# Retention with value and output weights multiplied ahead, and the score product as the last product

### What does this kernel compute?

```python
v = x @ Wv * (1.0 - DECAY)
k = jax.nn.sigmoid(x @ Wk + bk)
q = jax.nn.sigmoid(x @ Wq + bq)
# blocks of 128 tokens
a = jnp.einsum('bntd,bnsd->bnts', q, k) * decays
y = jnp.einsum('bnts,bnsv->bntv', a, v)
kv_blk = jnp.einsum('bntd,bntv->bndv', k, v * decays[T_BLK - 1, :, None])
kv2 = jnp.concatenate([jnp.zeros_like(kv_blk[:, :1]), kv_blk[:, :-1]], axis=1)
kv = jnp.einsum('nm,bmdv->bndv', block_decays, kv2)
y2 = jnp.einsum('bntd,bndv->bntv', q, kv) * decays[:, :1]
y = (y + y2).reshape(B, T, Dv)
return y @ Wo                      # added to x by the caller; x is layer-normed on entry
```

### What was edited?

The product of the value and output weights is formed once on the chip, from four transposes, four float32 matmuls and one copy, and is then split in the place of the two. The values are then already those of the output, the score product takes the scores as stationary operand and gives rows of tokens, and its result is added to x. Two banks hold the result (7 and 5). The mix's split and the output projection are gone, and so is the use of `a0xh` for y, so the next sequence's moments wait for the transposes that read `a0xh` and no longer for the update of x.

```diff
-W_SPLIT = {k: i + 1 for i, k in enumerate(("q", "k", "v", "o", "w1", "w2"))}
+W_SPLIT = {k: i + 1 for i, k in enumerate(("q", "k", "vo", "w1", "w2"))}
...
+            def retention_weights():          # TensorE
+                yield 46.0
+                q.wait_ge("w_dmac", 16)
+                q.wait_ge("w_dma2", 176)
+                v = bank(7)
+                for k in range(2):
+                    for m in range(2):
+                        ins = tr(v[:, m * D + k * P:m * D + (k + 1) * P], raw0["v"][:, k * D + m * P:k * D + (m + 1) * P])
+                ins.then_inc(s["w_vT"])
+                banks.after(7, "w_vc", 1)
+                yield 47.5
+                q.wait_ge("w_vc", 1)
+                v = bank(6)
+                for k in range(2):
+                    for m in range(2):
+                        ins = e.matmul(v[:, k * D:(k + 1) * D], wvT[:, m * D + k * P:m * D + (k + 1) * P], raw0["o"][:, m * D:(m + 1) * D],
+                                       start=m == 0, stop=m == 1)
+                ins.then_inc(s["w_vo"])
+                banks.after(6, "w_sl", W_SPLIT["vo"])
...
-            def a0_mix(b):
-                ...
-                for c in range(2):
-                    bk = 7 - 2 * c
-                    cs = slice(c * P, (c + 1) * P)
-                    for kb in range(NT):
-                        yield S + 24.0 + 4.0 * c + 0.9 * kb
-                        ...
-                        ins = three(v[:, kb * P:T], vv[:, 0, kb, cs], vv[:, 1, kb, cs], am[:, 0, o:o + w], am[:, 1, o:o + w], kb == 0, kb == NT - 1)
-                    ins.then_inc(s["a0_y"])
-                    banks.after(bk, "a0_yl", 2 * b + c + 1)
...
             def a0_out(b):
                 S = at_a0(b)
+                vv, am = a0["v"], a0["a"]
                 for tp in range(2):
-                    yield S + 36.0 + 1.4 * tp
-                    q.wait_ge("a0_yl", 2 * b + 2)
-                    v = bank(4 + 2 * tp)
+                    bk = 7 - 2 * tp
                     for i in range(2):
-                        ts = qrows(2 * tp + i)
-                        for k in range(2):
-                            ins = three(v[:, i * D:(i + 1) * D], yT[:, 0, k, ts], yT[:, 1, k, ts], w0["o"][0][:, k, :], w0["o"][1][:, k, :], k == 0, k == 1)
+                        t = 2 * tp + i
+                        for kb in range(t + 1):
+                            if kb in (0, 2):
+                                yield S + 24.0 + 2.4 * t + 0.4 * kb
+                            g, _, o, _ = a0_columns(kb)
+                            q.wait_ge("a0_vl", 2 * b + kb // 2 + 1)
+                            q.wait_ge("a0_al", 3 * b + g + 1)
+                            if i == 0 and kb == 0:
+                                v = bank(bk)
+                            ts = slice(o + (t - kb) * P, o + (t - kb + 1) * P)
+                            ins = three(v[:, i * D:(i + 1) * D], am[:, 0, ts], am[:, 1, ts], vv[:, 0, kb, :], vv[:, 1, kb, :], kb == 0, kb == t)
                     ins.then_inc(s["a0_o"])
-                    banks.after(4 + 2 * tp, "a0_xu", 4 * b + 2 * tp + 2)
+                    banks.after(bk, "a0_xu", 4 * b + 2 * tp + 2)
...
             def a0_moments(b):                # ScalarE; a0_front likewise
...
-                q.wait_ge("a0_xu", 4 * b)
+                q.wait_ge("a0_xT", 2 * b)
...
-            def a0_mix(b):                    # ScalarE
-                S = at_a0(b)
-                for c in range(2):
-                    yield S + 28.0 + 4.0 * c
-                    q.wait_ge("a0_y", 2 * b + c + 1)
-                    e.activation(yT[:, 0, c, :], psum[:, 7 - 2 * c, :], ACT.Copy, scale=YS / (AS * VS)).then_inc(s["a0_yh"])
...
-            def a0_mix(b):                    # VectorE
-                S = at_a0(b)
-                for c in range(2):
-                    yield S + 29.0 + 4.0 * c
-                    q.wait_ge("a0_yh", 2 * b + c + 1)
-                    e.scalar_tensor_tensor(yT[:, 1, c, :], psum[:, 7 - 2 * c, :], YS / (AS * VS), yT[:, 0, c, :],
-                                           ALU.mult, ALU.subtract).then_inc(s["a0_yl"])
...
             def a0_update(b):
...
-                    yield S + 37.0 + 1.4 * tp
+                    yield S + 29.0 + 5.0 * tp
...
-                        e.scalar_tensor_tensor(x, psum[:, 4 + 2 * tp, i * D:(i + 1) * D], cst[:, C_OUT:C_OUT + 1], x, ALU.mult, ALU.add).then_inc(s["a0_xu"])
+                        e.scalar_tensor_tensor(x, psum[:, 7 - 2 * tp, i * D:(i + 1) * D], cst[:, C_OUT:C_OUT + 1], x, ALU.mult, ALU.add).then_inc(s["a0_xu"])
```

More of the change, by code:

```diff
@@ L19 @@
 WS, XS, HS = 64.0, 64.0, 16.0
-QS, AS, VS, YS = 1024.0, 16.0, 256.0, 4.0
+QS, AS, VS = 1024.0, 16.0, 1024.0
+WVO = 512.0
 SLS, VA = 16.0, 16.0
@@ L144, in shape_constants @@
     c[:, C_MASK:C_MASK + (NT + 1) * P] = np.concatenate([far[0]] + far, 1)
-    c[:, C_OUT] = DECAY ** i / (YS * WS)
+    c[:, C_OUT] = DECAY ** i / (AS * VS)
     c = c.astype(np.float32)
@@ L516, in build @@
                 "dve", "w_dmac", "w_dmag", "w_dmau", "w_dmat", "w_dmad", "w_dma2", "w_dma3", "w_qy", "w_qr", "w_q", "w_sq", "w_pw", "w_se", "w_T", "w_h", "w_l", "w_b",
-                "w_sh", "w_sl", "w_k", "w_g",
+                "w_sh", "w_sl", "w_k", "w_g", "w_vT", "w_vc", "w_vo",
                 "xin0", "xin1", "xin2", "xin3", "out",
@@ L576, in build @@
               "gap": sb("f0gap", [P, 704], f32, stA)}
-        w0 = {n: [sb(f"a0w{n}{m}", [P, 2, D], f16, stB) for m in "hl"] for n in "qkvo"}
+        w0 = {n: [sb(f"a0w{n}{m}", [P, 2, D], f16, stB) for m in "hl"] for n in ("q", "k", "vo")}
         bias0 = sb("a0b", [P, 2, 2], f32, stB)
@@ L593, in build @@
                    "kT": sb("a0kT", [P, 2, 2, T], f16, stB), "v": sb("a0v", [P, 2, NT, D], f16, stB), "a": sb("a0a", [P, 2, 10 * P], f16, stB)})
-        yT = a0["xh"][:, :, :].rearrange("p t d -> p (t d)").bitcast(f16).rearrange("p (m c t) -> p m c t", m=2, c=2)
         stB.close()
@@ L616, in build @@
         raw0 = {"q": a0["af"][:, 0, :], "k": a0["af"][:, 1, :], "v": a0["kf"][:, 0, :], "o": a0["qf"][:, 0, :]}
+        wvT = a0["kf"][:, 1, :]
         raw_se, raw_w1, raw_w2 = wslot[:, 0:8 * D], wslot[:, 8 * D:8 * D + 2 * HID], wide[:, 2048:4096]
@@ L653, in raw_split @@
                 return raw_w2.rearrange("p (j d) -> p j d", d=D), [w[:, :, :] for w in w2]
-            return raw0[key].rearrange("p (k n) -> p k n", k=2), [w[:, :, :] for w in w0[key]]
+            src = psum[:, 6, :] if key == "vo" else raw0[key]
+            return src.rearrange("p (k n) -> p k n", k=2), [w[:, :, :] for w in w0[key]]
         def sync(e, q, banks):
@@ L889, in a0_front @@
                     yield S + 6.5 + 1.5 * g
-                    q.wait_ge("w_sl", W_SPLIT["o"])
+                    q.wait_ge("w_sl", W_SPLIT["vo"])
                     i, c = divmod(g, 2)
@@ L909, in a0_values @@
                         for k in range(2):
-                            ins = three(v[:, i * D:(i + 1) * D], xT_(ns, k, 0), xT_(ns, k, 1), w0["v"][0][:, k, :], w0["v"][1][:, k, :], k == 0, k == 1)
+                            ins = three(v[:, i * D:(i + 1) * D], xT_(ns, k, 0), xT_(ns, k, 1), w0["vo"][0][:, k, :], w0["vo"][1][:, k, :], k == 0, k == 1)
                     ins.then_inc(s["a0_v"])
@@ L931, in a0_scores, with a0_out @@
                     banks.after(bk, "a0_af", 3 * b + g + 1)
-            def a0_mix(b):
+            def a0_out(b):
                 S = at_a0(b)
                 vv, am = a0["v"], a0["a"]
-                for c in range(2):
-                    bk = 7 - 2 * c
-                    cs = slice(c * P, (c + 1) * P)
-                    for kb in range(NT):
-                        yield S + 24.0 + 4.0 * c + 0.9 * kb
[L941 to L945, removed]
-                        ins = three(v[:, kb * P:T], vv[:, 0, kb, cs], vv[:, 1, kb, cs], am[:, 0, o:o + w], am[:, 1, o:o + w], kb == 0, kb == NT - 1)
-                    ins.then_inc(s["a0_y"])
-                    banks.after(bk, "a0_yl", 2 * b + c + 1)
@@ L950, in a0_out @@
-            def a0_out(b):
-                S = at_a0(b)
                 for tp in range(2):
-                    yield S + 36.0 + 1.4 * tp
-                    q.wait_ge("a0_yl", 2 * b + 2)
-                    v = bank(4 + 2 * tp)
+                    bk = 7 - 2 * tp
                     for i in range(2):
-                        ts = qrows(2 * tp + i)
-                        for k in range(2):
-                            ins = three(v[:, i * D:(i + 1) * D], yT[:, 0, k, ts], yT[:, 1, k, ts], w0["o"][0][:, k, :], w0["o"][1][:, k, :], k == 0, k == 1)
+                        t = 2 * tp + i
[9 more added lines that the diff above has]
+                            ins = three(v[:, i * D:(i + 1) * D], am[:, 0, ts], am[:, 1, ts], vv[:, 0, kb, :], vv[:, 1, kb, :], kb == 0, kb == t)
@@ L1258, in f1_combine @@
                     banks.after(bk, "f1_xu", 4 * j + 2 * tp + 2)
-            return [weights(),
```

(25 more changed lines are left out.)

### What does the profiler show before the change?

One profiled execution on the slowest core, in us unless ns is written; L12 is line 12 of the kernel. 1 busy time (PEld: TensorE's weight loads), 2 busy tenths in 40 slices (PEclk: granted clock), 3 DMA queues, 4 the chain that ended last, 5 costly groups with the idle time before them and its releaser, 6 DMA issues.

```text
span 2581.7 us, 54517 instructions
## 1 busy us (share of the span) xinstructions
PE 2337.3 (91%) x22748; PEld 1779.9 (69%) x22748; DVE 1892.3 (73%) x3201; ACT 1681.8 (65%) x2940; POOL 880.3 (34%) x631
## 2 busy tenths in 40 slices
PE   2889989888999998999898989989898989999999
PEld 2556666666777776777676767667676768777788
DVE  8788889997896887777878777668777774542631
ACT  4476666555757684776757575757767586675666
POOL 1222122212413221363536344453626264132122
PEclk9899999998999998999999999999999999999999
DMA  5000000000000000000000000000000000000000
GB/s 177 19 1 1 1 1 1 1 1 1 1 1 1 1 1 26 2 18 10 14 14 14 14 4 24 2 26 2 14 22 14 22 2 10 9 1 9 9 10 9
DMA packets 34981, 33.08 MB, mean 13 GB/s; under 512 B 7664, under 2 KB 34096, under 8 KB 34736
## 3 DMA queue, kind: packets, MB, share of 16 engines
q1 hardware_dynamic: 34736, 29.60, 3.5%
HBM read 12.54 MB, written 4.19 MB: 6 GB/s over the span
## 4 chain that ended last, share of the span: by engine, by line
PE 67%; DVE 18%; ACT 7%; issue 4%; POOL 2%; SPq 1%; DMA 1%; DVEq 0%; ACTq 0%
PE psum L747 17%; PE psum L749 16%; PE psum L748 16%; PE psum L753 6%; PE psum L1174 2%; PE psum L1176 2%; PE psum L1025 2%; PE psum L1175 2%; PE psum L1078 2%; DVE a1pr L1939 1%; PE psum L1055 1%; ACT a1PT L1481 1%; DVE a1nm L1916 1%; POOL a1pr L2177 1%; SPq L722 1%
## 5 line engine op out<-in xcount | busy, mean ns | idle before, releaser
L2190 POOL TENSOR_TENSOR f1hT<-f1g,f1hT 128x512 f16<-128x512 f32 x256 | 306.6, 1202 | 641.3 <-ACT f1hT L1584 640.5
L2177 POOL TENSOR_TENSOR a1pr<-a1PT,a1pr 128x1024 f16<-128x1024 f32 (+1 forms) x176 | 360.7, 2051 | 293.4 <-DVE a1pr L1939 293.3
L747 PE MATMUL psum<-f1sl,f1w1h 128*128 128x256 f16 x1024 | 285.1, 278 | 9.8 <-ACT f1g L1579 7.7
L747 PE MATMUL psum<-f1w2h,f1hT 128*128 128x256 f16 x1024 | 281.4, 275 | 6.1 <-issue 3.9
L748 PE MATMUL psum<-f1sl,f1w1h 128*128 128x256 f16 x1024 | 284.6, 278 | 0.0
L749 PE MATMUL psum<-f1sl,f1w1l 128*128 128x256 f16 x1024 | 284.3, 278 | 0.0
L748 PE MATMUL psum<-f1w2l,f1hT 128*128 128x256 f16 x1024 | 280.5, 274 | 0.0
L749 PE MATMUL psum<-f1w2h,f1hT 128*128 128x256 f16 x1024 | 280.4, 274 | 0.0
L1916 DVE TENSOR_REDUCE a1nm<-psum 128x2 f32<-128x768 f32 (+3 forms) x176 | 197.9, 1124 | 59.5 <-PE psum L1005 58.4
L1939 DVE CAST a1pr<-a1PT 128x1024 f16<-128x1024 f32 (+1 forms) x176 | 173.6, 988 | 77.6 <-ACT a1PT L1481 64.0
L2166 POOL TENSOR_TENSOR f0h<-f0Y,f0sc 128x704 f32<-128x704 f32 x64 | 91.4, 1428 | 326.4 <-DVE f0Y L1786 326.3
(11 more groups left out here) (344 smaller groups left out, 6904.1 us busy)
## 6 DMA issues: line engine op xcount, KB each, us to landing
a1Q<-a1st SPq DMA_DIRECT2D x96, 64.0 KB, 2.6
a1K<-a1st SPq DMA_DIRECT2D x96, 64.0 KB, 2.6
x<-in_L_attn_x SPq DMA_DIRECT2D x8, 512.0 KB, 8.0
out<-x SPq DMA_DIRECT2D x8, 512.0 KB, 3.0
wslot<-in_L_ffn_w SPq DMA_DIRECT2D x1, 1024.0 KB, 8.7
wraw<-in_L_ffn_w SPq DMA_DIRECT2D x1, 1024.0 KB, 5.9
wslot<-in_L_ffn_slot_embeds SPq DMA_DIRECT2D x1, 1024.0 KB, 8.2
a1Q<-a1mr SPq DMA_DIRECT2D x64, 4.0 KB, 1.7
```

What stands on the lines that cost most here:

```text
L747: e.matmul(out, lh, rh, start=start, stop=False)
L2177: e.tensor_tensor(a1["pr"][:, i % 2, 1, :, 0:w], a1["PT"][:, i % 2, :, 0:w], a1["pr"][:, i % 2, 0, :, 0:w], ALU.subtract).then_inc(s["a1_pl"])
L2190: e.tensor_tensor(hT1[:, c % 2, 1, 2 * hp:2 * hp + 2, :], gg[:, hp % 2, :, :], hT1[:, c % 2, 0, 2 * hp:2 * hp + 2, :], ALU.subtract).then_ ...
```

### How long did it take before?

| what | value |
|---|---|
| median of 3 runs | 2584.41 us (2579.6 to 2589.17) |
| the profiled execution, its span | 2581.7 us |
| TensorE (PE) busy | 2337.3 us, 91% |
| weight loads (PEld) busy | 1779.9 us, 69% |
| VectorE (DVE) busy | 1892.3 us, 73% |
| ScalarE (ACT) busy | 1681.8 us, 65% |
| GpSimd (POOL) busy | 880.3 us, 34% |
| chain that ended last | PE 67%, DVE 18%, ACT 7%, issue 4% |
| mean granted TensorE clock | 0.971 |

### What happened to the run time?

About level: a run takes 0.38% less time than it did.

The kernel after takes 2574.02 us (median of 11 runs, 2567.88 to 2578.81) against 2583.51 us for the kernel before (11 runs): the ratio is 0.9962, with a 95% interval of 0.9951 to 0.9972, so it is 9.5 us faster. The profiled execution has a span of 2569.9 us, against 2581.7.

A forecast was written before the change was run, and what follows sets the result against it. No engine was clearly the only limit, TensorE and VectorE both nearly full: VectorE's 11 us at least, TensorE's 21 us at most, minus 1 for setup, the middle taken, 2584.4 - 15.4 = 2569 us, range 2553 to 2585 us.

The forecast's parts named there:

- TensorE loses 21 us and VectorE 11 us of work: Eight retention sequences: dropping the output projection saves 21.1 us of TensorE, dropping 16 evictions saves 10.9 us of VectorE.
- The stage saves at least VectorE's share and at most TensorE's, so 15 to 16 us: Retention between feed-forward tiles, 120 to 530 us: the two limits alternate, so the middle of 11 and 21 us, minus setup.
- The lower bound of 11 us: Retention stretch: VectorE's share of the removed work, its missing evictions, was to give at least 11 us.
- The setup costs 0 to 2 us, from 2 to 3 us of TensorE: Setup: four transposes, four single-precision matmuls and one copy take 2 to 3 us of TensorE, counted as 0 to 2 us.
- What is gained early is kept, as TensorE leads later: After 780 us TensorE leads by far, busy 126.2 of 130 us, so the early gain should be kept.
- The scheduler could interleave worse and eat the gain: Newly computed order: worse interleaving of feed-forward and retention eats the gain and 15 us more, about 2600 us; slower by over 0.5%: 0.08.

### Why was the prediction right in the sign and why its reason did not hold?

The main cause of the measured 9.5 us is the new order of the instructions that the scheduler computed for the changed program: the removed time counts only inside it. With the same work removed from the old kernel and every engine's order kept, the time was 2583.5 us, ratio 1.0005 (0.9995 to 1.0016): no gain. The new order alone is no gain either: with the 192 matmuls put back into it, and not even VectorE's splits, the kernel took 2591.7 us, 8.2 us more than the old kernel. Only both together are faster, and by how much depends on the order drawn: with one number of the scheduler's model altered the change measured 10.9 us slower, with another number altered 57.8 us faster.

- *TensorE loses 21 us and VectorE 11 us of work.* Right. 192 matmuls at 0.11 us each and 16 splits of 0.68 us are gone, and the busy times fell by 23.3 and 13.6 us.
- *The stage saves at least VectorE's share and at most TensorE's, so 15 to 16 us.* This is the step that failed. Both queues looked nearly full (114 to 119 and 113 to 120 of 130 us), but the removed work stood where the engines would have waited anyway. In the fixed old order 19.0 us less of TensorE's busy time became 19.3 us more idle time. TensorE's waits for two kinds of feed-forward instructions on VectorE grew by 16.1 us: the feed-forward's loop through several engines set the pace, and its waits filled the holes. The lower bound of 11 us was therefore no bound: in the old order the saving was 0.
- *Value of the same work in the new order.* It is not zero there. Adding 192 matmuls of that size to the new kernel in its own order cost 17.7 us, adding 16 VectorE passes 4.9 us. What an instruction is worth is thus a property of the order as much as of the instruction: the same TensorE work was worth nothing in one order and 17.7 us in the other.
- *The setup costs 0 to 2 us, from 2 to 3 us of TensorE.* The total agrees: without the product the kernel took 2572.9 us against 2574.0, which the runs do not tell apart. The term under it was too small, as the product took 1.09 + 3.76 = 4.85 us of TensorE. The first sequence's feed-forward pass ended 9.0 us late (131.1 instead of 122.1), and 3.7 us of that went away with the product; the rest stayed without it.
- *What is gained early is kept, as TensorE leads later.* Wrong as an argument. With the first feed-forward tile put ahead of the weight merges the retention stage ended 17.0 us and the feed-forward 21.8 us earlier than in the changed kernel, and the total was 2575.3 us, no better than 2574.0. From 1040 to 1700 us TensorE did 25 us less in that run. In the changed kernel itself the last feed-forward update came 18.6 us earlier than in the old one, and 6.8 us of that were lost behind it. The later stages, too, depend on their order.
- *The scheduler could interleave worse and eat the gain.* This was given as the strongest way to the other side, and it is what happened when one number of its model was altered (2575.8 us for the old kernel, 2586.7 for the changed one).

The measured time lies in the forecast range of 2553 to 2585 us, 5 us from the forecast, but that is luck: the sum behind it was not the mechanism. The gain of 0.38% also fell into the class within 0.5%, which had been given 0.35, and not into that of over 0.5%, which had been given 0.57. Whether the change has a gain of its own, averaged over orders, stays open: the three differences of -9.5, +10.9 and -57.8 us have a mean of -18.8 us and scatter far too much for three of them to tell. Open too is what the shorter chain of a sequence is worth, as no run altered it alone. Why one order is some 30 us better than another was not followed further than to TensorE's idle time. In the pair of orders that differ most it carries 20.9 us of the 54.7 us between the two profiled executions. The granted clock does not explain the 9.5 us, as it was the lower one in the faster kernel (0.965 against 0.971).

### What carries over to other kernels?

Where a program computes the order of its instructions, a change of the work is also a draw of a new order. Measure the scatter first, by altering a number of the scheduler's model that changes the order alone (here that moved one and the same program by up to 38 us), and trust a difference only if it is larger than that, or over several pairs of orders. To learn what some work is worth, take it out with every engine's order kept: two queues that are each about 90% busy can both lose work without a change of the stage, if a loop through several engines sets the pace.

### What did the hardware show beside it?

A VectorE tensor_scalar on 128x32 numbers, 0.18 us at the median of 16, took 0.87 us where it was issued during a GpSimd product of two SBUF tensors: in the old kernel with the work removed and its order kept, it ran from 162.25 to 163.12 us and the product from 161.70 to 163.08. In the old kernel itself a PSUM-reading split stood ahead of it; there the same instruction started 0.46 us later and took 0.27 us, to 162.98, and the product ended at 162.95. So the end of both lay at the end of the GpSimd instruction, and 0.6 us of work removed from VectorE turned into 0.6 us of waiting inside an instruction that the profile counts as busy. Not every VectorE instruction is held up: in the old kernel a tensor_reduce started at 162.00 us, during the product, and took its usual 0.68 us. The Trainium skill, page "SBUF — State Buffer", section "SBUF: two separate sides", says that the port pair that VectorE shares with GpSimd is an exclusive lock for a VectorE instruction in a 2-port mode or with two SBUF inputs, and that the later one blocks fully. By that rule a tensor_scalar in such a mode ends behind the product, and this trace agrees, with 163.12 against 163.08 us; the mode itself does not stand in the trace.
